# A new order of stages in the local-attention layers: mixing behind the turns of q and k

## The diff under test

No operation is added or dropped. The lists of stages of all five programs are put in a new order, and some lags change: `mix` and `copy_mix` from 6 to 5, `turn_probs` from 5 to 4, `mlp_variance` from 10 to 9, `mlp_log` from 10 to 9, `mlp_shift` from 7 to 6. On TensorE `mix` moves from between the projections of q and k to behind `transpose_qk`; v is projected before k. `ROTATING` follows the new order. The ends of the lists follow too.

```diff
--- before.py
+++ after.py
@@ -677,9 +677,9 @@
                 sem("up_made"), sem("gelu_made"), sem("hidden_made"), sem("down_made"), sem("y_ready"))
 
             NG_ALL = UNITS // GB
-            ROTATING = (("q", 0, 1), ("up2", 13, GB), ("mix", 6, 1), ("k", 0, 1), ("v", 4, 1), ("scores", 2, 1), ("out", 6, 2),
-                        ("up0", 11, GB), ("mean", 7, GB), ("up1", 11, GB), ("variance", 10, GB), ("down", 13, GB), ("kT", 1, 1),
-                        ("qT", 1, 1))
+            ROTATING = (("q", 0, 1), ("up2", 13, GB), ("v", 4, 1), ("k", 0, 1), ("scores", 2, 1), ("up0", 11, GB), ("out", 6, 2),
+                        ("down", 13, GB), ("up1", 11, GB), ("qT", 1, 1), ("kT", 1, 1), ("mix", 5, 1), ("mean", 7, GB),
+                        ("variance", 9, GB))
             pair_of, turn = {}, 0
             for step in range(UNITS):
                 for stage, lag, every in ROTATING:
@@ -687,9 +687,9 @@
                     if 0 <= u < UNITS and u % every == every - 1:
                         pair_of[stage, u // every] = (2, 3, 1, 2, 3, 1)[turn] if turn < 6 else (turn - 6) % 4
                         turn += 1
-            END = (("up2", 44), ("mix", 186), ("v", 188), ("scores", 190), ("down", 44), ("kT", 191), ("qT", 191), ("v", 189),
-                   ("scores", 191), ("mix", 187), ("v", 190), ("out", 93), ("variance", 45), ("v", 191), ("mean", 46), ("mix", 188),
-                   ("mix", 189), ("variance", 46), ("up0", 45), ("up1", 45), ("up2", 45), ("mix", 190), ("mix", 191), ("down", 45),
+            END = (("up2", 44), ("v", 188), ("scores", 190), ("down", 44), ("kT", 191), ("qT", 191), ("v", 189), ("scores", 191),
+                   ("mix", 187), ("v", 190), ("out", 93), ("variance", 45), ("v", 191), ("mean", 46), ("mix", 188), ("mix", 189),
+                   ("variance", 46), ("up0", 45), ("up1", 45), ("up2", 45), ("mix", 190), ("mix", 191), ("down", 45),
                    ("out", 94), ("out", 95))
             BESIDE = {("mean", 47): 3, ("up0", 46): 2, ("variance", 47): 3, ("up1", 46): 3, ("up2", 46): 2, ("down", 46): 2,
                       ("up0", 47): 3, ("up1", 47): 2, ("up2", 47): 3, ("down", 47): 3}
@@ -780,10 +780,10 @@
 
             def sp(sp):
                 for step in range(UNITS):
-                    place_probs(step - 5, sp)
                     layer, into = step // NB, step % NB
                     if layer < DEPTH - 1 and into == NB - 1:
                         load_qk(sp, layer + 1, 1)
+                    place_probs(step - 5, sp)
                     if 0 < layer < DEPTH and into == 3:
                         load_v(sp, layer)
                     place_v(step - 4, sp)
@@ -953,20 +953,19 @@
                 for step in range(2, UNITS):
                     project(step, 0)
                     mlp_up(step - 13, 2)
-                    mix(step - 6)
+                    project(step - 4, 2)
                     project(step, 1)
-                    project(step - 4, 2)
                     scores(step - 2)
+                    mlp_up(step - 11, 0)
                     project_out(step - 6)
-                    mlp_up(step - 11, 0)
+                    mlp_down(step - 13)
+                    mlp_up(step - 11, 1)
+                    transpose_qk(step - 1, 0)
+                    transpose_qk(step - 1, 1)
+                    mix(step - 5)
                     mlp_mean(step - 7)
-                    mlp_up(step - 11, 1)
-                    mlp_variance(step - 10)
-                    mlp_down(step - 13)
-                    transpose_qk(step - 1, 1)
-                    transpose_qk(step - 1, 0)
+                    mlp_variance(step - 9)
                 mlp_up(179, 2)
-                mix(186)
                 project(188, 2)
                 scores(190)
                 mlp_down(179)
@@ -1156,27 +1155,26 @@
                 copy_qk(0, 0)
                 yield
                 for step in range(2, UNITS):
+                    mlp_square(step - 9)
                     square(step, 0)
                     reciprocal_norms(step - 1)
                     mlp_gelu(step - 13, 2)
                     mlp_affine(step - 11)
-                    mlp_shift(step - 7)
+                    mlp_root(step - 10)
+                    copy_v(step - 4)
                     square(step, 1)
-                    copy_mix(step - 6)
-                    copy_v(step - 4)
                     exponentials(step - 4)
+                    mlp_gelu(step - 11, 0)
                     prepare(step + 1)
-                    mlp_log(step - 10)
-                    mlp_root(step - 10)
-                    mlp_gelu(step - 11, 0)
                     mlp_gelu(step - 11, 1)
-                    mlp_square(step - 9)
+                    copy_qk(step - 1, 0)
                     copy_qk(step - 1, 1)
-                    copy_qk(step - 1, 0)
+                    copy_mix(step - 5)
+                    mlp_log(step - 9)
+                    mlp_shift(step - 6)
                 reciprocal_norms(191)
                 exponentials(188)
                 mlp_gelu(179, 2)
-                copy_mix(186)
                 copy_v(188)
                 mlp_square(183)
                 copy_qk(191, 1)
@@ -1348,21 +1346,20 @@
                     if step < UNITS and step % NB == 0:
                         start_layer(step // NB)
                     products(step, 0)
-                    turn_probs(step - 5)
+                    sum_squares(step, 0)
                     mlp_hidden(step - 13, 2)
                     products(step, 1)
                     mask_scores(step - 2)
-                    sum_squares(step, 0)
-                    mlp_centre(step - 7)
-                    add_out(step - 6)
                     mlp_hidden(step - 11, 0)
                     add_down(step - 13)
+                    mlp_hidden(step - 11, 1)
+                    add_out(step - 6)
+                    row_sums(step - 4)
                     sum_squares(step, 1)
-                    mlp_hidden(step - 11, 1)
-                    row_sums(step - 4)
+                    row_maxima(step - 2)
+                    turn_probs(step - 4)
+                    mlp_centre(step - 7)
                     clamp_norms(step)
-                    row_maxima(step - 2)
-                turn_probs(187)
                 row_sums(188)
                 mlp_hidden(179, 2)
                 mask_scores(190)
@@ -1458,11 +1455,11 @@
                 pool.wait_ge(zeroed, 3)
                 for step in range(2, UNITS):
                     rotate(step - 1, 1)
+                    lower(step - 3)
+                    normalise(step - 1, 0)
+                    mlp_scale(step - 10)
                     normalise(step - 1, 1)
-                    normalise(step - 1, 0)
-                    lower(step - 3)
                     rotate(step, 0)
-                    mlp_scale(step - 10)
                     normalise_probs(step - 4)
                 rotate(191, 1)
                 normalise(191, 1)
```

## The program it belongs to

```python
def attn_layer(x, Wqkv, qs, ksc, Wo):
    qkv = x @ Wqkv
    q, k, v = heads(qkv)
    q, k = l2norm(q) * qs, l2norm(k) * ksc
    q, k = rotary(q), rotary(k)
    # windows of 32 queries against 64 keys
    sim = einsum('bhwie,bhwje->bhwij', q, look(k)) * 8.0
    attn = softmax(where(mask, -max, sim), -1)
    out = einsum('bhwij,bhwje->bhwie', attn, look(v))
    return out @ Wo

def ffn_layer(x, g, b, W1, b1, W2, b2):
    xn = layernorm(x) * g + b
    a, gate = split(xn @ W1 + b1)
    return a * gelu(gate) @ W2 + b2

for i in range(6):
    x = attn_layer(shift_tokens(x), ...) + x
    x = ffn_layer(shift_tokens(x), ...) + x
```

## The kernel as it stood

| | before |
|---|---|
| time, median of 3 runs | 3292.22 us (3281.83 to 3293.3) |
| the profiled execution: its time | 3281.16 us |
| its span | 3279.4 us, granted TensorE clock 0.988 of full |
| PE busy | 3156.7 us (96%) |
| DVE busy | 2940.1 us (90%) |
| POOL busy | 2638.2 us (80%) |
| ACT busy | 2368.1 us (72%) |
| chain that ended last | POOL 62%, issue 22%, PE 9%, ACT 3%, DVE 3% |

### Its profile

One profiled execution on the slowest core, in us unless ns is written; L12 is line 12 of the kernel. 1 busy time (PEld: TensorE's weight loads), 2 busy tenths in 40 slices (PEclk: granted clock), 3 DMA queues, 4 the chain that ended last, 5 costly groups with the idle time before them and its releaser, 6 DMA issues.

```text
span 3279.4 us, 137108 instructions
## 1 busy us (share of the span) xinstructions
PE 3156.7 (96%) x59429; PEld 1915.5 (58%) x59460; DVE 2940.1 (90%) x3353; ACT 2368.1 (72%) x4288; POOL 2638.2 (80%) x1408
## 2 busy tenths in 40 slices
PE   7988999999999999999999999999999999998997
PEld 4554566656656566665666665656656666654554
DVE  6888999999999999999999999999999999965888
ACT  6875677767777777777676777777777777767896
POOL 1238989889898899898888988889988888863667
PEclk9998999999999999999999999999999999999998
DMA  3002433434433444334434334443344343350000
GB/s 98 2 1 66 125 118 112 132 115 121 124 112 118 132 127 122 114 116 125 127 119 121 113 115 125 131 124 116 114 123 127 118 125 118 115 160 1 2 12 18
DMA packets 229229, 336.46 MB, mean 103 GB/s; under 512 B 39062, under 2 KB 151060, under 8 KB 228244
## 3 DMA queue, kind: packets, MB, share of 16 engines
q1 hardware_dynamic: 228628, 327.68, 32.6%
HBM read 124.14 MB, written 102.76 MB: 69 GB/s over the span
## 4 chain that ended last, share of the span: by engine, by line
POOL 62%; issue 22%; PE 9%; ACT 3%; DVE 3%; POOLq 0%; DMA 0%; SPq 0%; DVEq 0%; ACTq 0%
POOL f_rotated L1431 27%; POOL f_rotated L1439 12%; POOL f_probs L1423 11%; POOL f_probs L1417 11%; ACT x_expo L1849 1%; ACT x_expo L417 1%; PE psum L1674 1%; PE psum L1684 1%; POOL f_centred L1446 1%; PE psum L325 1%; DVE x_negmax L509 1%; PE psum L1698 1%; PE psum L1702 0%; PE psum L275 0%; DVE x_f_cen L2050 0%
## 5 line engine op out<-in xcount | busy, mean ns | idle before, releaser
L829 PE MATMUL psum<-w_qkv,f_xs 128*128 128x512 f32 x2304 | 1104.5, 615 | 13.0 <-DVE f_times_sin L1248 8.9
L1431 POOL TENSOR_TENSOR f_rotated<-f_times_cos,f_times_sin 128x1024 f32<-128x1024 f32 x384 | 909.5, 2369 | 2.9 <-DVE f_times_sin L1248 2.8
L1439 POOL TENSOR_TENSOR f_rotated<-f_rotated,f_rnorm 128x1024 f32<-128x1024 f32 x384 | 723.2, 1904 | 30.3 <-POOL f_rotated L1431 2.2
L829 PEld LDWEIGHTS psum<-w_qkv,f_xs 128*128 128x128 f32 x2304 | 409.3, 191 | 412.4 <-issue 373.9
L1054 ACT ACTIVATE f_squares<-psum 128x1024 f32<-128x1024 f32 x384 | 393.6, 1025 | 301.8 <-PE psum L829 301.8
L1423 POOL TENSOR_TENSOR f_probs<-f_probs,f_rowsum 128x1024 f32<-128x1024 f32 x192 | 365.7, 1905 | 263.3 <-DVE f_rowsum L1289 263.2
L1247 DVE TENSOR_TENSOR f_times_cos<-psum,rot 128x1024 f32<-128x1024 f32 x384 | 467.6, 1218 | 61.3 <-ACT f_squares L1054 56.6
L1074 ACT COPY f_qkT<-psum 128x1024 f32<-128x1024 f32 x384 | 369.8, 1013 | 179.5 <-PE psum L841 179.5
L1248 DVE TENSOR_TENSOR f_times_sin<-psum,rot 128x1024 f32<-128x1024 f32 x384 | 465.8, 1213 | 0.0
L1255 DVE TENSOR_REDUCE f_sumsq<-f_squares 128x16 f32<-128x1024 f32 x384 | 463.2, 1208 | 0.0
L1417 POOL TENSOR_TENSOR f_probs<-f_probs,f_negmax 128x1024 f32<-128x1024 f32 x192 | 365.0, 1901 | 1.2 <-DVE f_negmax L1280 1.2
(11 more groups left out here) (178 smaller groups left out, 5147.9 us busy)
## 6 DMA issues: line engine op xcount, KB each, us to landing
f_v_moved<-f_v SPq DMA_DIRECT2D x768, 128.0 KB
turned_blocks<-w_qkv SPq DMA_DIRECT2D x192, 512.0 KB, 3.0
f_probsT<-turned_blocks SPq DMA_DIRECT2D x768, 128.0 KB, 2.8
w_qkv<-in_l_wqkv SPq DMA_DIRECT2D x18, 512.0 KB, 4.1
w_o<-in_l_wo SPq DMA_DIRECT2D x6, 512.0 KB, 4.8
w_qkv<-in_ctxT SPq DMA_DIRECT2D x1, 2048.0 KB, 8.7
w<-in_l_w SPq DMA_DIRECT2D x6, 341.0 KB
out<-x_f_result SPq DMA_DIRECT2D x7, 256.0 KB, 2.2
```

Source lines behind the costliest of these rows:

```text
L829: mm = pe.matmul(pairs[i][:, j * BANK:(j + 1) * BANK], xs[g % 2][:, u % GB, :], w_qkv[:, part * INNER + j * BANK:part * INNER + (j + 1) * ...
L1431: pool.tensor_tensor(rotated[u % 2][:, part].rearrange("p h (s d) -> p s h d", s=2), halves(times_cos[part][:, :]), halves(times_sin[part] ...
L1439: pool.tensor_tensor(rt, rt, rnorm[u % 2][:, part * H:(part + 1) * H].unsqueeze(2).broadcast_to([P, H, HD]), ALU.mult).then_inc(normalised ...
```

## On the chip

The kernel needs nearly the same time, 0.34% less.

| | before | after |
|---|---|---|
| time, median of 20 runs each | 3285.38 us (3276.96 to 3298.6) | 3274.56 us (3264.8 to 3289.22) |
| ratio, 95% interval | | 0.9966 (0.9956 to 0.9977) |
| the profiled execution: its time | 3281.16 us | 3285.56 us |
| its span, granted clock | 3279.4 us, 0.988 | 3283.8 us, 0.980 |
| PE, DVE, POOL busy in the span | 3156.7, 2940.1, 2638.2 us | 3147.2, 3025.6, 2630.8 us |

The kernel became 11 us faster, a third of one per cent. The execution profiled after took 11 us more than its kernel's median, and the one before 4 us less than its own, so the two spans must not be subtracted; stretches inside them can be compared.

A forecast was written before the change was run, and what follows sets the result against it. TensorE was taken to bound the local layers. From 3292 us, 48 us came off for the switch; 10 us for the stall at v and 10 us lost cancelled, giving about 3244 us; predicted 3245 us, between 3190 and 3298.

The forecast's parts named there:

- TensorE sets the step: Local layers: TensorE is the limit, busy 2387.33 of 2400 us, so time saved per step is all on the path.
- a switch is worth 0.2 to 0.3 us: Local layers: one switch fewer per step saves 0.2 to 0.3 us of 14.0, 38 to 57 us over 190 steps.
- The 0.19 us that I read between q's passes and mix: On TensorE: gap from q's passes streamed by 1509.75 to mix's first matmul at 1509.94, counted towards the saved switch.
- The 0.1 us that I added for leaving mix: On TensorE: leaving mix put at another 0.1 us per step, added to the 0.19 us gap.
- the 48 us of the sum: Local layers: saving from the removed switch entered in the forecast, from 38 to 57 us over 190 steps.
- the stall at v vanishes, worth some 10 us: TensorE at v: the occasional long stall (2 us, at 1558.66) may vanish, worth some 10 us.
- 10 us are lost again, in a loop between VectorE and GpSimd: Late GpSimd division leaves VectorE idle at its transpose, TensorE soon behind it: 10 us taken off the gain.
- the feared stall of 0.6 us in every step: Slower side: VectorE-GpSimd loop and PSUM buffers taken later stall each step 0.6 us, ending about 3345 us; slower chance 0.18.
- VectorE's slack matters: Local layers: VectorE's slack falls from 0.95 to 0.7 us per step, counted against the gain.

## Review

### Why the time came out 11 us lower and not 48

**The main cause of the measured outcome.** The change takes one switch between whole-array and small-tile matmuls out of each step, and the kernel is bound by TensorE, so this is a gain: 0.198 us per step, 38 us over 190 steps. Most of it came back as new waits of TensorE, above all for mix's input. In the traces, over the 158 steps from step 32 to step 190, 31 us were saved in undisturbed work and 26 us came back (14.6 us beyond undisturbed work before, 40.8 us after). Of these 26, 20 us are at mix: waits ahead of it rose from 1.4 to 14.6 us, all of them for the transfers that bring the turned probabilities (each of the ten ended 0.5 to 1.0 us after the last packet of these), and pauses inside it from 0 to 7.0 us. So the stretch became only 4.5 us shorter, 2207.8 instead of 2212.3 us.

In the first 30 steps, where the local layers fill up, the same saving would be 6 us, and 1.3 were left; TensorE ran 13.6 us longer at its lower clock there, an estimated 7 us, a term for which the prediction had nothing. The local layers of the two profiled executions thus account for some 6 of the 10.8 us by which the medians differ. Where the other 5 lie isn't shown. Part of them may be chance in how many executions lose some 8 us ahead of the local layers, as five of the twenty of the changed kernel did.

**That TensorE sets the step, so that a saved switch counts.** Right, and shown: with one tiny 64x64 matmul put between q and v in every step, TensorE's way from q to scores grew by 0.45 us, and the kernel by 88 us (190 x 0.45 = 86).

**That a switch is worth 0.2 to 0.3 us.** Right at its lower edge. From q to scores the passes took 1.914 + 3.631 us with mix between them and 5.347 us without. The gap at the entry of a small tile is 0.094 us (a step of 0.523 instead of 0.429 us between starts), and the first pass of a whole-array stage after a small tile costs 0.104 more. The 0.19 us that I read between q's passes and mix were both of these: 0.094 for entering mix, and 0.104 that q's own first pass took behind the turns, which a stage behind small tiles pays after the change too. The 0.1 us that I added for leaving mix counted the second part twice, so the 48 us of the sum should have been 38. Mix follows the turns at 1.15 us from their first matmul, just as q did before, so mix behind the turns is indeed free as long as its input is there. The Trainium skill, "TensorEngine Tiling (Array Packing)", section "Key Properties", says that a change of tiling mode drains TensorE. The trace agrees for the change between whole array and small tiles, with 0.198 us for there and back.

**That the stall at v vanishes, worth some 10 us.** Only in part. At the start of a layer it came four times before, 2.1 us each, and is now two stalls of 3.0 and 3.3 us: 8.4 us became 6.3.

**That 10 us are lost again, in a loop between VectorE and GpSimd.** This is the step that failed: the term was mis-sized, 26 us over 158 steps instead of 10 in all, and it arose at another place. GpSimd's wait for the row sums stayed (240.2 and 250.1 us). VectorE's transpose did move up to the end of GpSimd's division (0.1 us behind it instead of 1.5), but didn't wait for it; nor did the feared stall of 0.6 us in every step come, as 40.8 us over 158 steps are 0.26 us each. The losses stand at mix, which I had taken to be ready whenever it was called. It wasn't far from its input even before: from the transpose's end to mix there lay typically 9.4 us before and 9.3 us after, with two transfers, one behind the other, in between. But the last packet of these transfers now comes 1.7 us (median) ahead of mix instead of 2.7, and mix never started less than 0.5 us behind it. How little there is to spare was shown by a run in which the row sums came 1.2 us later in VectorE's order: the transpose waited 0.84 us for GpSimd in nearly every step, waits ahead of mix rose to 21.6 us and pauses inside it to 20.7 us, and the kernel took 3338.28 us, by the ratios 58 us more than the changed one.

The waits ahead of mix have two parts. Five of the ten, 9.6 us, come at the end of a layer, where the load of k's weights now goes ahead of the transfers and waits for k's projection, the last of the three. That order isn't a slip: with the transfers first again the kernel took 3286.12 us, ratio 0.9999 (0.9985 to 1.0012). The next layer's weights then came about 4 us later relative to TensorE's turns, and scores waited 18.8 us for the products instead of 6.2. Either order pays at that place. The other five, about 5 us, are spread over the layers; they too are waits for the transfers, and what delayed each of them was not isolated.

**That VectorE's slack matters.** It shrank more than I had reckoned, and mattered less. I had 0.7 us per step; it became 0.46 us (78 us of 172 steps), as the clamp of the norms now stands where GpSimd is at work and is held until GpSimd's instruction ends, 918 ns instead of 319. With the clamp taken off VectorE the changed kernel took 3272.07 us, ratio 0.9955 (0.9934 to 0.9977), and the waits ahead of mix stayed at 15.0 us. The hold costs a few microseconds: 4 to 6 by the medians of two pairs of runs whose intervals overlap, 2.5 and 10.9 in their traces.

**What stays open.** One thing is why the transfers of the probabilities now take 1.1 us longer to land. Another is the pauses inside mix, near its 77th to 96th matmul. They were in every trace with mix behind the turns (1 to 13 of them) and in none of the kernel before, with or without its clamp; with mix alone put back behind q in the changed kernel there was one, of 0.9 us, and seven of 1.1 to 1.8 us stood inside scores. The profile books them as issue, without a releaser. Two things in the traces point to the supply of instructions. The pauses stand at fixed places: five of the changed kernel's six come back at the same matmul of the same unit in other runs of that order (the 77th of unit 94 in three traces). And over all nine traces there are 41 pauses over 0.6 us inside turns, scores and mix between 600 and 2880 us; in 40 of them a packet of the queue that the profile names "instruction" had started 2.2 to 2.8 us before TensorE went on, while that queue starts one only about every 6 us. No run varied the supply, so this is a strong hint and not shown.

And in the first steps of the local layers TensorE ran longer at its lower clock in the changed kernel (see below). The traces of the other runs go with the place of mix: 37.5 to 44.4 us at the lower clock up to 450 us in the six kernels with mix behind the turns, 20.5 to 27.3 us in the three with mix behind q. Why is open.

### What to carry to other kernels

When TensorE sets the pace, count the switches between whole-array and small-tile stages and put small-tile stages side by side: each pair of switches saved here was worth 0.2 us. Before moving a stage to such a place, measure how long its inputs have been ready there, including transfers through DRAM, over many steps and at the layer boundaries; a stage that follows its input by a microsecond or two turns delays into stalls of the engine that sets the pace. When adding up from two traces what was saved and what was lost, take both over the same steps, and check the difference against the length of that stretch. A short VectorE operation should not be placed beside a GpSimd instruction that it has to wait out: put it where GpSimd is idle, if that place doesn't delay something dearer.

### What the runs showed of the hardware

- A VectorE `tensor_scalar` on 128x32 took 0.12 us with GpSimd idle and 1.07 us beside it. The products that make a new layer's rotation tables, two SBUF inputs of 128x64, showed the same at the start of a layer after the change:

```profile
2006.33 0.21 DVE L1231 TENSOR_TENSOR rot<-consts,head_scales 128x64 f32<-128x64 f32 x1
2006.46 1.92 DVE L1233 TENSOR_TENSOR rot<-consts,head_scales 128x64 f32<-128x64 f32 x1
2008.30 1.93 DVE L1231 TENSOR_TENSOR rot<-consts,head_scales 128x64 f32<-128x64 f32 x1
2010.16 1.93 DVE L1233 TENSOR_TENSOR rot<-consts,head_scales 128x64 f32<-128x64 f32 x1
```

```profile
2006.32 1.98 POOL L1414 TENSOR_TENSOR f_probs<-f_probs,f_negmax 128x1024 f32<-128x1024 f32 x1
2008.26 3.75 POOL L1436 TENSOR_TENSOR f_rotated<-f_rotated,f_rnorm 128x1024 f32<-128x1024 f32 x2
```

  The first, which starts within 0.01 us of GpSimd's instruction, takes 0.21 us; each of the others ends within 0.1 us or so of the GpSimd instruction beside it. Large VectorE operations with one input in PSUM kept their 1.21 us beside the same instructions.
- Late in rows of 96 to 128 short matmuls (mix, turns and mix, or scores), TensorE paused for 0.8 to 2.3 us in the changed kernel and its variants, never in the kernel before (between 600 and 2880 us). In 40 of 41 such pauses a packet of the instruction queue had started 2.2 to 2.8 us before the pause ended.
- A single small-tile matmul between two whole-array stages cost 0.45 us, more than twice the 0.198 us of switching to a long small-tile stage and back.
- TensorE's granted clock, between 240 and 450 us, where the local layers fill up, was 0.94 of full before and 0.91 after. It drops there to the lower of its two levels (1.2 of 2.4 GHz) for 3 to 10 us at a time. From the first turns (at 242.1 us before, 250.6 us after) to 450 us that makes 23.9 us before and 37.5 us after:

```profile
240.00:450.00 210.00, 188.33 (x4005) 114.33 (x4006) 191.83 (x197) 126.45 (x164) 189.75 (x97) 0.94 0.32 97
```

```profile
240.00:450.00 210.00, 185.24 (x3776) 116.27 (x3775) 192.44 (x191) 124.56 (x162) 188.05 (x96) 0.91 0.31 93
```

  The first is of the kernel before, the second of the changed one. Half of the difference of 13.6 us, 7 us, is an estimate of its price.
